# An attention block with routed experts: key and query weights folded, one routing pass for eight tiles, low and high picks in turn, overflow loop in the sixth expert

**Profile.** The page is one execution under the profiler, slowest core; times in us unless marked ns, Lnnn a source line. Parts: engine busy times, 40 slices in busy tenths (PEclk is TensorE's granted clock), DMA queues, the critical chain, the costliest instruction groups (busy, mean ns, idle before and its releaser), DMA issues.

```text
span 118.1 us, 1808 instructions
## 1 busy us (share of the span) xinstructions
PE 92.9 (79%) x536; PEld 73.4 (62%) x536; DVE 68.6 (58%) x241; ACT 52.6 (45%) x137; POOL 51.7 (44%) x74
## 2 busy tenths in 40 slices
PE   5997979882996973049989999857899999897900
PEld 2474767721495861049969887654798887585900
DVE  5493558899962951017926754810946878144691
ACT  0445569567984401015517689211546364314000
POOL 7279350325777777400000037762636364660220
PEclk9999999965569999756999999995599999999997
DMA  2997999999211112156200001111010131013805
GB/s 59 366 420 293 382 403 283 364 409 333 97 45 45 45 45 68 45 167 192 55 0 0 0 6 43 46 33 33 17 33 17 33 106 33 25 56 67 286 3 178
DMA packets 9705, 15.16 MB, mean 128 GB/s; under 512 B 1152, under 2 KB 7808, under 8 KB 8928
## 3 DMA queue, kind: packets, MB, share of 16 engines
q1 hardware_dynamic: 7360, 11.86, 29.4%
q0 software_dynamic: 1216, 2.17, 6.2%
q10 hardware_dynamic: 1120, 1.02, 2.6%
HBM read 10.09 MB, written 4.95 MB: 127 GB/s over the span
## 4 chain that ended last, share of the span: by engine, by line
PE 53%; DVE 16%; issue 11%; another core or an unknown queue 9%; ACT 7%; DVEq 1%; ACTq 0%
PE bank L1036 8%; PE bank L1128 8%; PE bank L1094 7%; PE bank L1096 7%; PE bank L1095 6%; PE bank L1078 3%; DVE x L913 2%; DVE x L642 2%; PE bank L1082 2%; ACT xn L524 2%; PE bank L986 2%; PE bank L976 2%; PE bank L1138 2%; PE bank L945 1%
## 5 line engine op out<-in xcount | busy, mean ns | idle before, releaser
L1094 PE MATMUL bank<-xgT,w_hi 128*128 128x288 f32 x64 | 24.8, 387 | 9.6 <-DVE xgT L821 7.4
L389 POOL DMA_INDIRECT parts<-qT,xg x12 | 11.6, 970 | 28.3 <-ACT qT L538 25.6
L524 ACT ACTIVATE xn<-bank 128x288 f32<-128x288 f32 x32 | 13.1, 408 | 20.7 <-PE bank L1096 12.5
L1094 PEld LDWEIGHTS bank<-xgT,w_hi 128*128 128x128 f32 x64 | 13.0, 204 | 13.2 <-DVE xgT L821 9.1
L829 DVE TENSOR_TENSOR kT<-bank,xn 128x288 f32<-128x288 f32 x24 | 11.0, 457 | 16.3 <-issue 6.4
L1096 PE MATMUL bank<-xgT,w_hi 128*128 128x288 f32 x64 | 19.9, 311 | 0.0
L1095 PE MATMUL bank<-xgT,w_lo 128*128 128x288 f32 x64 | 19.8, 309 | 0.0
L381 POOL DMA_INDIRECT expert_rows<-tok,slot x16 | 16.6, 1036 | 5.5 <-issue 5.5
L1128 PE MATMUL bank<-kT,w_sb 128*128 128x288 f32 x42 | 14.6, 432 | 0.0
L1036 PE MATMUL bank<-ones 128*128 128x512 bf16 x36 | 12.6, 510 | 1.2 <-DVE mean_of L593 1.2
L1095 PEld LDWEIGHTS bank<-xgT,w_lo 128*128 128x128 f32 x64 | 13.2, 206 | 0.6
(11 more groups left out here) (171 smaller groups left out, 169.2 us busy)
## 6 DMA issues: line engine op xcount, KB each, us to landing
w_sb<-in_w1T SPq DMA_DIRECT2D x2, 1024.0 KB, 10.0
w_sb<-in_w3T SPq DMA_DIRECT2D x2, 1024.0 KB, 12.6
w_sb<-in_w2T SPq DMA_DIRECT2D x2, 1024.0 KB, 21.6
expert_rows<-xg SPq DMA_DIRECT2D x1, 1179.0 KB, 19.4
xg<-expert_rows SPq DMA_DIRECT2D x8, 147.4 KB, 4.5
parts<-zeros SPq DMA_DIRECT2D x1, 1024.0 KB
w_sb<-parts SPq DMA_DIRECT2D x4, 256.0 KB, 3.9
x_sb<-in_x SPq DMA_DIRECT2D x2, 256.0 KB, 4.3
```

Of the source, the lines that this page charges most:

```text
L389: nc.gpsimd.indirect_dma_start(parts[:, :], bass.IndirectOffsetOnAxis(ap=xg[:, e, k, D:D + 1].bitcast(U32), axis=0), y_sb[e % NY][0:L, k * ...
L524: nc.scalar.activation(sil[j % 2], ps_a[j % 2][:, 0:CAP], ACT.Silu).then_inc(s_sil, 1)
L1094: mm(ps[:, 0:CAP], w_hi[k][:, at], xT[:, 1, :], start=True, stop=False)
```

**Timings so far.**

| | us |
|---|---|
| time, median of 3 (lowest to highest) | 122.02 (119.02 to 122.25) |
| the profiled execution: its own time | 119.93 |
| the profiled execution: its span in the trace | 118.1 |
| TensorE matmul busy | 92.9 (79% of the span) |
| VectorE busy | 68.6 (58%) |
| ScalarE busy | 52.6 (45%) |
| GpSimd busy | 51.7 (44%) |

**Task.**

```python
def attention(query, key, value, Wq, bq, Wk, bk, Wv, bv):
    Q = einsum('bsd,de->bse', query, Wq) + bq
    K = einsum('bsd,de->bse', key, Wk) + bk
    V = einsum('bsd,de->bse', value, Wv) + bv
    attn = softmax(einsum('bqe,bke->bqk', Q, K) / sqrt(128), axis=-1)
    return einsum('bqk,bkv->bqv', attn, V)

def experts(x, gate_w, w1, w2, w3):        # 8 experts, 2 per token
    xt = x.reshape(-1, 128)                # 1024 tokens
    top_vals, top_idx = top_k(xt @ gate_w.T, 2)
    top_w = softmax(top_vals, axis=-1)
    combine = einsum('tke,tk->te', one_hot(top_idx, 8), top_w)
    h = silu(einsum('td,ehd->eth', xt, w1)) * einsum('td,ehd->eth', xt, w3)
    ye = einsum('eth,edh->etd', h, w2)
    return einsum('te,etd->td', combine, ye).reshape(x.shape)

# x (8, 128, 128), ctx (8, 120, 128), hidden width 512, fp32
x = x + attention(layernorm(x), ctx, ctx, Wq, bq, Wk, bk, Wv, bv)
x = x + experts(layernorm(x), gate_w, w1, w2, w3)
```

**Change tried.** The query projection goes. One product of the two weight matrices is made at the start (`wqk`), the context is projected with it, the normalised tokens are multiplied with the result directly, and the biases enter by a product and a bias column. Top-two, counts, slots and pair weights are made once for eight tiles rather than twice for four; the pair weights stand ahead of the first one-hots on VectorE. The low and high picks of a tile follow each other. The first expert's low weight parts move from VectorE to GpSimd, some copies change engine, and ScalarE rounds the weights in another rhythm. The overflow loop moves from the last expert to the sixth (`OVE = 5`), its count is read some experts earlier, and the sorted outputs come back in two transfers rather than four. The zeros for the DRAM buffer lie in a part of `w_hi` that is written later.

```diff
+            for c in range(2):
+
+                k, cols = chunks[c]
+                pool.wait_ge(s_whi, c + 1)
+                nc.gpsimd.tensor_tensor(w_lo[k][:, cols], w13[k][:, cols], w_hi[k][:, cols],
+                                        ALU.subtract).then_inc(s_wlo0, 1)
             rsqrt(1, 0)
             rsqrt(1, 1)
...
+            pool.wait_ge(s_slot, 1)
+            pool.wait_ge(s_pw, 3)
             for g in range(G):
-                pool.wait_ge(s_slot, g + 1)
-                pool.wait_ge(s_pw, 3 * (g + 1))
                 pool.wait_ge(s_twin, g + 1)
...
             for e in range(LAST):
+                if e == KP:
+                    steps = overflow_steps(pool)
+                if e == OVE:
+                    overflow_out(steps)
...
             for q in range(1, B // 2, 2):
-                pool.wait_ge(s_part[q], 16)
+                pool.wait_ge(s_part[q // 2], 16)
...
+            def copy_wqk():
+                act.wait_ge(s_small_mm, 1)
+                nc.scalar.activation(wqk[:, :], ps_small[:, 0:WG + E], ACT.Copy).then_inc(s_wqk, 1)
+                act.wait_ge(s_wqk, 1)
+                act.wait_ge(s_ones, 2)
+                nc.scalar.activation(bias_w[:, :], ones_f[:, :], ACT.Copy, scale=wqk[:, WB:WB + 1]).then_inc(s_biasw, 1)
...
+                    if c == E + 1:
+
+                        act.wait_ge(s_cleared, 16)
                     nc.scalar.activation(w_hi[k][:, cols], w13[k][:, cols], ACT.Copy).then_inc(s_whi, 1)
...
+            copy_wqk()
             copy_kT(0)
-            copy_v(0)
             copy_xnT(0)
-            copy_qT(0)
-            copy_xnT(1)
             copy_kT(1)
             softmax(0)
-            copy_pT(0)
+            copy_v(0)
+            high_parts(0, 1)
             softmax(1)
-            high_parts(0, 1)
             copy_pT(1)
+            high_parts(1, 2)
             copy_x1T(0)
-            high_parts(1, 2)
             copy_x1T(1)
             normalise_rows(0)
             high_rows(0)
-            twin_rows(0)
-            exp_of_difference(0)
             normalise_rows(1)
             high_rows(1)
+            exp_of_difference()
+            twin_rows(0)
             twin_rows(1)
...
-
             act.wait_ge(s_warm, 1)
             nc.scalar.activation(warm[:, :], zeros8[:, 0:1], ACT.Silu).then_inc(s_warm, 1)
+            high_parts(2, 6)
...
-                    if c % 2 == 0 and e + 4 < E:
-                        high_parts(2 * (e + 4) + c // 2, 2 * (e + 4) + c // 2 + 1)
+                    if e < 3:
+                        at = 6 + HC * e + c
+                        high_parts(at, min(at + 1, 2 * E))
...
                     if c == 1 and e > KP:
                         copy_rows(e - 1)
-                    if c == 1 and e == LAST:
-                        overflow_hidden()
+                    if c == 3 and e == OVE - 2:
+                        steps = overflow_steps(act)
+                    if c == 1 and e == OVE:
+                        overflow_hidden(steps)
...
+                dve_.tensor_tensor(member[:, 0:B, :], oh[:, 0], oh[:, 1], ALU.add).then_inc(s_mem, 1)
+                link(dve_.tensor_tensor(vdiff[:, :], top[:, :, 1], top[:, :, 0], ALU.subtract))
...
+            def slots():
+
+                dve.wait_ge(s_rank, 1)
...
+            dve.wait_ge(s_wqk, 1)
+            dve_.scalar_tensor_tensor(out=gate_w[:, :], in0=wqk[:, WG:], scalar=-1.0 / D, in1=gwT_sb, op0=ALU.mult,
+                                      op1=ALU.add).then_inc(s_gatew, 1)
...
-            dve.wait_ge(s_q, 2)
-            dve_.tensor_scalar(grp(qT, 1), ps_q[1][:, :].rearrange("p (t s) -> p t s", t=TG), bq_sb[:, 0:1], None,
-                               ALU.add).then_inc(s_qT, 1)
+            dve.wait_ge(s_turn, 2)
+            dve_.tensor_copy(grp(xnT, 1), ps_xn[1][:, :].rearrange("p (t s) -> p t s", t=TG)).then_inc(s_xnT, 1)
             row_max(1)
             row_sum(0)
+            dve.wait_ge(s_pTp, 1)
+            dve_.tensor_copy(grp(pT, 0), ps_pT[0:C, :].rearrange("p (t s) -> p t s", t=TG)).then_inc(s_pT, 1)
...
+            norm_stats(1, 1, x1)
             shifts(0)
             dve.wait_ge(s_const, 15)
-            top_two(0)
-            norm_stats(1, 1, x1)
-            scaled_difference(0)
-            slots(0)
-            pair_weights(0)
-            low_parts(0, 1)
+            top_of(0)
             shifts(1)
-            top_two(1)
+            top_of(1)
+            members()
+            scaled_difference()
             low_rows(0)
-            scaled_difference(1)
-            slots(1)
-
-            dve.wait_ge(s_pick, 2)
+            slots()
+            low_rows(1)
+            pair_weights()
+            dve.wait_ge(s_pick, 1)
             one_hots(0, 0, B)
-            low_rows(1)
-            low_parts(1, 2)
-            pair_weights(1)
             def each(t):
                 return t[:, :].unsqueeze(2).broadcast_to([P, NOV, HC])
...
+            def small_products():
+
+
+                pe.wait_ge(s_small, 16)
+                pe.wait_ge(s_ones, 2)
+                mm(ps_small[:, 0:D], wkT_sb, wqT_sb, start=True, stop=True)
+                mm(ps_small[:, WB:WB + 1], wkT_sb, bq_sb, start=True, stop=True)
+                mm(ps_small[:, WU:WU + 1], wqT_sb, bk_sb, start=True, stop=True)
+                mm(ps_small[:, WG:WG + E], ones_f[:, :], gwT_sb, start=True, stop=True).then_inc(s_small_mm, 1)
+
...
+                pe.wait_ge(s_wqk, 1)
                 pe.wait_ge(s_ctx[g], 16)
-                mm(ps_k[:, 0:TG * C], wk_sb, grp(ctxT_sb, g), start=True, stop=True).then_inc(s_k, 1)
+                mm(ps_keys[g][:, 0:TG * C], wqk[:, 0:D], grp(ctxT_sb, g), start=True, stop=True).then_inc(s_k, 1)
+
+            def score_biases(g):
+
+                pe.wait_ge(s_biasw, 1)
+                mm(ps_s[g][:, 0:TG * C], bias_w[:, :], grp(ctxT_sb, g), start=True, stop=False)
...
-
-                    pe.wait_ge(s_gatew, 1)
                 for t in range(g * TG, (g + 1) * TG):
                     k = t % TG
-                    last = mm(ps_s[g][:, k * C:(k + 1) * C], qT[:, t, :], kT[:, t, :], start=True, stop=True)
+                    last = mm(ps_s[g][:, k * C:(k + 1) * C], xnT[:, t, :], kT[:, t, :], start=False, stop=(k == TG - 1))
...
+            def count_before():
+
+
+                pe.wait_ge(s_mem, 1)
+                r = ps_rank[:, 0:(B + 1) * E].rearrange("p (b e) -> p b e", b=B + 1)
+                mm(r, before[:, :], member[:, :, :], start=True, stop=False)
+                mm(r[:, 0:B, :], ones[:, :], region[:, :].unsqueeze(1).broadcast_to([P, B, E]),
                    start=False, stop=False)
-                for t in range(tiles):
-                    later = max(t + 1 - lo, 0)
-                    last = mm(r[:, later:, :], ones[:, :],
-                              member[:, t, :].unsqueeze(1).broadcast_to([P, nb - later, E]),
-                              start=False, stop=(t == tiles - 1))
+                for t in range(B):
+                    last = mm(r[:, t + 1:, :], ones[:, :], member[:, t, :].unsqueeze(1).broadcast_to([P, B - t, E]),
+                              start=False, stop=(t == B - 1))
                 last.then_inc(s_rank, 1)
...
-            pe.wait_ge(s_ones, 2)
+            pe.wait_ge(s_ones, 1)
             for i in range(8):
-                keep_busy(bank[i], 2)
+                keep_busy(bank[i], 1)
             pe.wait_ge(s_const, 3)
-            mean_weights()
+            small_products()
+            keep_busy(ps_av, 2)
             keys(0)
-            values(0)
+            score_biases(0)
             turn_xn(0)
-            queries(0)
-            turn_xn(1)
             keys(1)
             scores(0)
-            queries(1)
-            values(1)
+            turn_xn(1)
+            values(0)
+            score_biases(1)
             scores(1)
             turn_probs(0)
+            values(1)
...
-            count_before(0)
-            keep_busy(ps_av, 6)
-            count_before(1)
+            keep_busy(ps_av, 10)
+            count_before()
             keep_busy(ps_av, 8)
...
                 for t in range(B):
                     pe.wait_ge(s_onehot, B * e + t + 1)
                     if t % TG == 0:
-                        pe.wait_ge(s_x2hi, t // TG + 1)
+                        pe.wait_ge(s_x2lo, t // TG + 1)
                     mm(ps_xT[:, 0:CAP], x_hi[:, t, :], onehot[:, t, :], start=(t == 0), stop=False)
-                for t in range(B):
-                    if t % TG == 0:
-                        pe.wait_ge(s_x2lo, t // TG + 1)
                     mm(ps_xT[:, 0:CAP], x_lo[:, t, :], onehot[:, t, :], start=False,
                        stop=(t == B - 1)).then_inc(s_picked, 1)
...
+                    if e:
+                        pe.wait_ge(s_wlo, 2 * e)
+                    else:
+                        pe.wait_ge(s_wlo0, 2)
...
-            def overflow_products():
-                n = overflow_steps(pe)
```

(106 more changed lines are left out.)

93 lines of the change are left out of this document (30 added, 63 removed).

**Estimate beforehand.** A serial chain through attention, top-two and counts was taken to bound the kernel until the first expert has its tokens. 122.0 less 4.0 there and 0.6 at the overflow loop gave 117.4, stated as 117.5 us, range 113.5 to 121.0.

**After the run.** The kernel now needs 4.0% more time.

The changed kernel takes 124.84 us (median of 10 runs, 123.18 to 127.58); the kernel before, run beside it, 121.06 us (119.02 to 122.46). The ratio is 1.040, 95% interval 1.032 to 1.047: slower, where 117.5 us had been forecast. The profiled execution grew from a span of 118.1 us to 122.9 us. These are the head lines of its page.

The account below looks back on a forecast made before the run.

Parts of the forecast that it names:

- The query projection: On the chain before the first expert: 1.12 us of products and a copy about as long, 2.0 us off for both.
- The overflow loop: Holds TensorE 4.1 us; in the sixth expert about as long, with 0.6 us gained by reading the count early.
- two stops of 5.5 us: Stops in the profile with no cause named; if they follow the programs, the gain carries through.
- the other case: The stops end with GpSimd's token transfers, starting only about a microsecond earlier; much of the gain is swallowed.
- The forecast's own way to a slower kernel: One more 5.5 us stop and 1.6 us of routing not gained: 124.6 us; slower by over 2% had chance 0.12.
- The front: Serial chain through attention, top-two and counts until the first expert has its tokens; gains 4.0 us.
- routing in one pass: Takes first group's slots, pair weights and low weight part from between the two top-twos; 1.6 us gained.
- less 0.6: Given back at the front: pair weights and second low rows ahead of one-hots, longer dummy products perhaps holding counts or picks.
- The low pass: The first pick's separate low pass, 1.18 us, falls in with the high pass; 1.0 us counted as gain.
- The 0.65 us of issue: Issue time at the overflow loop, saved by reading the count early.

**Why the prediction was wrong.**

**The main cause.** The kernel became slower because TensorE's signals (the semaphore updates that tell the other engines that a product is done) are held while GpSimd issues a run of indirect transfers, and the change starts the run of sixteen token transfers 2.85 us later (30.50 us instead of 27.65). The second expert starts 3.1 to 3.4 us behind the last transfer: at 51.89 us before, at 54.16 us after. That the transfers hold the first expert is shown: with them left out it takes 7.8 us instead of 20.3 and the kernel 110.5 us instead of 124.8; with half of them, 9.5 us and 112.2 us. That a late start costs time is shown in direction: put into the kernel before as a single changed wait, it cost 3.1% (125.62 us against 122.61), with the transfers 4.5 us late rather than 2.85. It is not the whole loss. Of the 4.8 us by which the span grew, 2.3 lie ahead of the second expert's first product, 0.9 in the second expert and 3.1 in the fifth, which a run of nine output transfers holds; the rest gives 1.5 back. The second expert's 0.9 goes with the clock: behind the longer stop TensorE was granted 1.2 GHz for the second expert's first 5.4 us (to 59.53), before for 3.4 us (to 55.28).

**The step that failed.** The prediction had seen two stops of 5.5 us, one in the first expert and one in the fifth, and could not name their cause; a third piece, of 4.62 us in the first expert, it did not count. In its sum they stand unchanged: it took as likeliest that they follow the programs, and for the other case assumed that the token transfers "start only about a microsecond earlier". They start later: routing once for eight tiles makes the first transfer wait for all eight tiles' pair weights, ready at 29.46 us, where it used to wait for four tiles' (26.62 us) and ran beside the second half of the routing. The change shortened the chain that the profile shows and delayed the engine that really set the end of the first expert, which took 20.3 us instead of 15.0. As the first expert also starts 3.0 us earlier, it meets the run sooner: its first product came 9.2 us into the run before (36.87 against 27.65 us) and 3.3 us into it after (33.83 against 30.50 us), so more of the run lay ahead of it.

The forecast's own way to a slower kernel, one more stop of 5.5 us, came to 124.6 us, and 124.84 was measured. That is luck: the loss lies in the two experts that already had a stop, which grew by 5.3 and 3.1 us, and the front gained 3.0 us where that sum has 2.4.

**The front** (up to the first expert's first product). Forecast 4.0 us, measured 3.0 us, in other places than forecast, so that the two lie close is partly luck. It also varies: in nine traces with the changed front the first expert starts at 33.6 to 33.8 us (three) or 35.0 to 35.2 (six). In the six the first context product took 1.81 us instead of 1.07; the change also halves the dummy products at the very start, but whether that is why was not tried. The query projection was priced at 2.0 us and brought nothing: the first residual on VectorE starts at 18.11 us instead of 18.16. The second half of the context lands at 9.62 us, its product stands ahead of the first scores, and the copies that moved to VectorE (0.6 us each) then stand ahead of the residual. The one-hots start 0.8 us earlier; routing in one pass had been put at 1.6 less 0.6. The picks gave most: from the first one-hot to the end of the last pick 5.7 us became 3.0, where 1.0 had been counted. The low pass fell in as forecast, and, which the forecast did not have, the eight dummy products ahead of the picks took 1.9 us instead of 3.6, as TensorE's granted clock was at its upper level. The same window before and after (us, then each engine's busy time, granted clock, DMA share, GB/s):

```profile
26.00:34.00 8.00, 5.70 (x27) 3.15 (x26) 7.69 (x39) 6.62 (x14) 5.86 (x6) 0.50 0.61 194
```

```profile
26.00:34.00 8.00, 4.96 (x35) 3.44 (x36) 5.96 (x21) 7.18 (x16) 2.90 (x3) 1.00 0.46 187
```

That is 1.2 GHz before and 2.4 GHz after. Before, the lower level was granted from 24.56 to 34.80 us; TensorE had waited 0.63 us for the first group's members just ahead of it (to 24.03) and waited 2.30 us for the second group's within it. After, there is one such wait, of 0.76 us, and the clock did not fall before 45.88 us.

**The overflow loop.** Forecast 0.6 us less, and the sixth expert to the end got 0.8 us shorter. The prediction read 4.1 us for the loop, but 0.79 us of this are the expert's own products. The loop itself held TensorE from 100.18 us to the end of its last two products, 3.15 us:

```profile
100.18 0.65 issue
...
103.11 0.22 PE bank L1157 x2
```

After, between the end of the transposes ahead of it (93.62) and 95.91, it is 2.29 us:

```profile
93.30 0.33 PE bank L1157 x3
...
95.69 0.22 PE bank L1175 x2
```

The 0.65 us of issue is gone, as forecast: with the reading put back beside the loop it came back.

**The fifth expert.** It lost a further 3.1 us. That a run of nine output transfers holds it is shown: 6.3 us without them, 14.3 with them. Why the kernel before loses only 11.2 us there is open. Where the rows are weighed, when the count is read, ScalarE's rounding rhythm and the whole overflow part were each put back, and in the one trace of each it stayed between 14.1 and 15.1 us. The traces do show that TensorE is further in the kernel before when the signals come free: 2.1 us of the expert are left then (82.6 to 84.73 us), against 5.9 us in the changed kernel (84.4 to 90.35), where the granted clock was 1.2 GHz until 90.25. What lets more signals through before is not shown.

**Not settled either** is how exactly the run's end fixes the time. With the start 0.9 us earlier the kernel took 121.2 to 124.0 us, and in one trace the second expert began 2.6 us before the run was over while the hold went on inside it. Nor is the share of the overflow part: with all of it put back the ratio to the kernel before was 1.017 instead of 1.040, though the time in microseconds, 125.24, was no lower and the one trace shows no gain in the experts from the fifth on.

**What to carry to other kernels.**

A stop that the profile can't name is not a constant to carry along: find out which engine's run it begins and ends with before pricing a change, and leave that run out once to see its size. Merging two passes into one saves instructions on the engine that makes them, but whatever started after the first pass now starts after the last; look for the asynchronous work behind it. Here the token transfers wanted an early start more than the routing wanted fewer instructions.

**What was not expected of the hardware.**

While GpSimd issues indirect transfers at one in 1.27 us, TensorE's semaphore updates come late, first in step (the first one over 0.3 us late stands at 39.01 us in the changed kernel, 8.5 us into the run, and at 42.09 us in the kernel before, 14.4 us into it) and then up to 12.6 us behind the products' ends in the profile, in the changed kernel at intervals that are mostly multiples of 0.7 us. What is still held is released in a bunch (0.03 to 0.05 us apart) 1.8 to 2.7 us after the run's last transfer: in the kernel before, with half the transfers and with the late start the run is over at 48.80, 40.38 and 52.65 us, and the last signal of the picks comes at 50.91, 42.13 and 55.32 us. ScalarE and VectorE then show idle time whose releaser is "remote" or "unknown", and TensorE looks idle. A short run of three output transfers (3.3 us) holds little: behind the last one of the changed kernel, over at 111.80 us, signals are at most 0.7 us late (112.67), and 1.4 us where the overflow's transfer follows the three (kernel before, 106.53).

The Trainium skill, "Perfetto Trace Analysis", section "Tensor Engine Instruction (MATMUL, LD_WEIGHTS)", says that the end of a product in the profile is computed from its size and that the semaphore update is pushed after it. The trace of the changed kernel fits that: outside the hold a pick ends at 30.32 us and its signal stands at 30.33, inside it the picks end at 40.6 us and the last signal comes at 53.18. Why the signals are held no run here shows. The Trainium skill, "NOTIFIC — the notification-queue block", section 7.1, says that the block which writes an engine's records holds back inside its own pipeline rather than lose one; whether that is at work here was not tried. Every execution on record has a span taken from a trace, so none shows the kernel without records being written.
